# One order of work for each engine, and a gate by tanh, in an attention and feed-forward kernel

### Which function is being tuned?

```python
x = L0_attn_x                                        # (4, 1024, 256) f32
x = x + layernorm(attn(layernorm(x)))
x = x + layernorm(ffn(layernorm(x)))

# attn: 16 heads of 16, 4 key and value heads, rotary angles, causal
q, k, v = x @ Wq + bq, x @ Wk + bk, x @ Wv + bv
attn = softmax(where(causal, rope(q) @ rope(k).T, -inf)) * 256 ** -0.5
return (attn @ v) @ Wo + bo

# ffn: hidden width 704, weights quantised to -1, 0, 1
hidden = sigmoid(x @ quantize(w1).T) * (x @ quantize(w2).T)
return hidden @ quantize(w3).T
```

### What was edited?

The functions that made the one list are gone. In their place stand strings of letters, one letter for a step and one string for each engine and stage (start, a whole batch, the last batch); the n-th use of a letter is the n-th step of that kind. The steps themselves keep their work. In the gate, sigmoid(a) * b becomes (tanh(a / 2) + 1) * b, with the half taken into the scale of the second weight matrix.

```diff
-GROUP_MAXIMA = (0.0, 0.94)
-PROJECT_TO = 0.45
-KEYS_AFTER = 3
-EARLY_MAXIMA = 0.4
-EARLY_FROM = 0.2
-OUT_FROM = (0.45, 0.5)
-OUT_TO = 0.95
-TAIL_MAXIMA = (0.0, 0.8)
-
-MID_PRODUCTS = (1, 1, 1, 1, 1, 1, 1, 1, 1, 1, 0)
-MID_MAXIMA = (0, 0, 0, 0, 0, 0, 0, 0, 1, 2, 3)
-DOWN_LAG = 3
-LAST_PARTS = (3, 16)
 A_BANKS = 3
...
-def batch_steps(more):
...
-    products = [x for k in range(1, HT) for x in up_tile(k)[:2]]
-    mid, gated, nexts = [], up_tile(0)[2:], nexts[n_early:]
-    for stage, n, m in zip(turned_back(1, 1) + staged(range(CB, NT), OUT_STAGES), MID_PRODUCTS, MID_MAXIMA):
-        take, products = products[:n], products[n:]
-        mid += spread([(1, x) for x in stage], [x for _, x in take], 0.1, 0.6)
-        mid += gated
-        gated = [x for _, (name, *k) in take if name == "up_other" for x in up_tile(k[0])[2:]]
-        mid += [(0, x) for x in nexts[:m]]
-        nexts = nexts[m:]
...
-WHOLE, LAST = batch_steps(True), batch_steps(False)
-
-START = ([(0, x) for x in PROJECT + [("total",), ("turn_keys",), ("quantise", 0), ("quantise", 1)]]
-         + spread([(1, ("max", 0, u)) for u in range(NA)],
-                  [("turn_weights", n) for n in range(2 * KT)] + [("quantise", 2)]
-                  + [("turn_weights", n) for n in range(2 * KT, 3 * KT)], 0.1, 0.9)
-         + [(0, ("split", 0)), (0, ("turn_queries_max", 0))])
-START = [x for _, x in START]
...
+KINDS = {"s": "score", "v": "values", "m": "max", "i": "split", "Q": "turn_queries", "q": "turn_queries_max", "k":
+         "keep_values", "t": "turn_out", "n": "normal", "b": "turn_back", "w": "times_wo", "y":
+         "y_spread", "Z": "y_mean", "r": "residual", "a": "add_x", "x": "x1_spread", "X": "x1_mean", "c":
+         "scaled", "h": "split_x", "T": "turn_x1", "G": "up_gate", "O": "up_other", "g": "gate", "p":
+         "parts", "d": "down", "D": "down_mean", "f": "finish", "A": "stats_x", "B": "mean_x", "C":
+         "norm_x", "E": "turn_x", "P": "project", "R": "rotated", "K": "turn_keys", "M": "max_next", "I":
+         "split_next", "N": "turn_next_max", "o": "total", "z": "quantise", "W": "turn_weights"}
+
+
+def numbered(n):
...
+SCALAR_STEPS = {"values": [(g, qd) for g in range(NG) for qd in ENDS]}
+GPSIMD_STEPS = {"score": [(g, qd, GH - 1) for g in range(NG) for qd in DIAGONAL], "project": [(0,)]}
+
+
+def ordered(letters, steps, some={}):
+    taken, out = {}, []
+    for c in "".join(letters):
+        n = taken[c] = taken.get(c, -1) + 1
+        out.append((KINDS[c], *(steps | some)[KINDS[c]][n]))
+    return out
+
+
+TENSOR_START = ordered((
+    "EEPEPEPEPEPEPEPoPKmmmWmmmmmWmmmmmmWmmmmmmmmmmmmmmWmmmmmmmmWWq"), START_STEPS)
+TENSOR_WHOLE = ordered((
+    "smmsssmQmssmsmmvmssmsmmssmsvsssmmsmsssmmsmvvmssmmvmmsssmmvsmmssmmssmsmvmssmmstssmmmsssvvsssmmsmsqsvm"
+    "ssmssmmssvvsmssmmmsssmvssmmmsssvssmssmmvvsmsmsmssmmtsmmssvmsssmQmmsssmmvmmstsmmsssvvsssmmmsssqmvsssm"
+    "mmsssmsvmssmmssvvmmsssvssmmssvssmmsstssmmsvvssmmmssbsmmvvsmssbmsmsmmssmsvssmmmssvmmsstsmssvssEvEsssP"
+    "qvvEPEPEsssPEsssPssEPssstEsPsssPsssvvvvsstKbvsswssswMsssMwsssMMswsssvsssvsssvTMssvssTssMsvMMvTMvMTtM"
+    "GbMMwOwMGwMOwGOGOGTOGTMOMMTMTMMGOGMOGMMdOMdMMGOMMGOGMOMMdMMdMMddNdd"), STEPS)
+TENSOR_LAST = ordered((
+    "ssmsssmsmsmsmvmssmmvssmmsssmmsssmssmmssmvvmssmmsmQmsmssmvmmmsvmmsssmmtsmmssmvmsmmsssmmsvsmsssvssqssv"
+    "mmssmvvmssmsmmstssmmsvsssmvsssmmssmQmssvmsmmssvmmsssmmtvsmmsssmmsmsvsmssmsmmvmsssmmmsssvssvssqmssvvm"
+    "ssmmsssmmvmssmsmvssmmmsstmssvssmssmsmsmsvvbmsssmmmbssmmsvsmsmmssmvmssmmmssmsvmsssmmstsvsssvsssqvssss"
+    "sssvvsssvssstssvsssssvvssstbssswsswssswvsswsssvssssvsssvsssTvssTssvvvTtTbGwwOwwGOGOGOGOTGTTTOGOGOGdO"
+    "dGOGOdGOddddd"), STEPS)
+
+SCALAR_START = ordered((
+    "EEEEEEEPPEPPPPKWWWWWWq"), START_STEPS, SCALAR_STEPS)
+SCALAR_WHOLE = ordered((
+    "sssssssQsssssssssssssvsssssssssssssssssssssssssqssssssssssvsssssssssssssssssvssssssQssssssssssssssqs"
+    "ssssssssssvssssssssssssssssvsssbsssssssssbsssssssssEssssEqvEEEsssEsssssEssssEssssssvssKbssssssssssss"
+    "sssssshhssssTsssssshThTvTbgpggphphggTThhpTTgpgpgpgppgpggppN"), STEPS, SCALAR_STEPS)
+SCALAR_LAST = ordered((
+    "ssssssssssssssssssssssvssssssQssssssssssssssssssqssssvsssssssssssssssQsssssvsssssssssssssssssssssssq"
+    "sssssssvssssssssssssssssvbssssssssssbssssssssssssssssqsssssssvsssssssssssssvsssbssssssssssssssssshss"
+    "sshTssssssThhvTTbgpgpgghhppThThTgTgppgggpppggppgp"), STEPS, SCALAR_STEPS)
+
+VECTOR_START = ordered((
+    "PPRRPPRRPPRRPPRRozzmmmmmmmmmmmmmmmzmmmmmmmmmmmmmmmmmmmmmi"), START_STEPS)
+VECTOR_WHOLE = ordered((
+    "mmmmmmmmmmmmmmmmmmmmmmmmmmmmmmmmmmmmtinmmmAmmmmAAmmmmmmmmAmmmmmmmmmtmmAnmmmmmmmmtmmniBmmmmmmmmCmmmmm"
+    "CmmCmmtmmnmmAAmmmAmBmmmmmCmmmmmtmniCCCCPRPPRRPPRRtPPRnPRRtnwyZwyMZMrrwaaxxXwXyyZZccMMrraaxXxXMcMcMMM"
+    "MtnMMMwygZwyZrarwaxgXxwXyyZZcMrgcraaxxXXgMccMMMMggMMgMMMdgMDgMMfdgDMMfgMgMMdDMMfdMDMdfDIdDffdDdDff"), STEPS)
+VECTOR_LAST = ordered((
+    "mmmmmmmmmmmmmmmmmmmmmmmmmmmmmmmmmmmmitnmmmmmmmmmmmmmtnmmmmmmmmmmmtmmmmnmmmmmmmmimmmmmmmmmmmmmtmmmnmm"
+    "mmmmmmmmmmmmmmmmmmtnitntnwyZwyrZawxryawZyxZXXrracaxxXXccctnwyZwyrZgwyrZawaxxXXgryaZgccxrXagxXccggggd"
+    "DgdDgffgdDgdDffdDdfDfdDdDff"), STEPS)
+
+GPSIMD_START = ordered((
+    "P"), START_STEPS, GPSIMD_STEPS)
+GPSIMD_WHOLE = ordered((
+    "ssksssssssssssssBsssssBssssPssssZZXXZZhsshXXshshZZpXXZZhphXXhhpppppDppDfpppDfDffDDffDDff"), STEPS, GPSIMD_STEPS)
+GPSIMD_LAST = ordered((
+    "sssssssssssksssssssssssssssssZZZZXXshXXhssshhZZpZXXpZhhXXhhppppppDDpfppfDpDffDDffDDff"), STEPS, GPSIMD_STEPS)
 
 
 X_STEPS = ("turn_queries", "turn_queries_max", "turn_out", "turn_back", "times_wo")
-X_ORDERS = [[x for x in order if x[0] in X_STEPS] for order in (WHOLE, LAST)]
+X_ORDERS = [[x for x in order if x[0] in X_STEPS] for order in (TENSOR_WHOLE, TENSOR_LAST)]
 assert X_ORDERS[0] == X_ORDERS[1]
...
-        def run(do, b, nxt):
-
-            for name, *args in (LAST if nxt is None else WHOLE):
+        def run(do, order, b, nxt):
+
+            for name, *args in order:
                 if name in do:
                     do[name](b, *args)
                 elif name in do["next"]:
                     do["next"][name](nxt, *args)
 
-        def run_start(do):
-            for name, *args in START:
+        def run_start(do, order):
+            for name, *args in order:
                 if name in do:
                     do[name](0, *args)
 
...
                 act.wait_ge(gate_done, FROM + b * NK + max(0, k - 1))
-                nc.scalar.activation(sg[:, k % 2, :], psF[:, k % 2, :], ACT.Sigmoid,
-                                     scale=1.0 / XS).then_inc(sig_done, 1)
+                nc.scalar.activation(sg[:, k % 2, :], psF[:, k % 2, :], ACT.Tanh,
+                                     scale=0.5 / XS).then_inc(sig_done, 1)
 
...
                     dst, src = w3T[:, :, k * P:(k + 1) * P], src.rearrange("p (h d) -> p h d", d=P)
-                nc.scalar.activation(dst, src, copy).then_inc(wt_ready, 1)
+
+                nc.scalar.activation(dst, src, copy, scale=0.5 * HS / XS if i == 1 else 1.0).then_inc(wt_ready, 1)
...
                 dve.wait_ge(lo_ready, FROM + b * NK + max(0, k - 1))
-                nc.vector.scalar_tensor_tensor(out=gt[:, k % 2, :], in0=psF[:, 2 + k % 2, :], scalar=HS / XS,
-                                               in1=sg[:, k % 2, :], op0=ALU.mult, op1=ALU.mult).then_inc(gate_done, 1)
+                nc.vector.scalar_tensor_tensor(out=gt[:, k % 2, :], in0=sg[:, k % 2, :], scalar=1.0,
+                                               in1=psF[:, 2 + k % 2, :], op0=ALU.add, op1=ALU.mult).then_inc(gate_done, 1)
```

More of the change, by code:

```diff
@@ L67, in max_bank @@
     return n % A_BANKS, NA + max(0, n - A_BANKS + 1)
[L70 to L106, removed]
@@ L109, in staged @@
[L109 to L124, removed]
@@ L127, in up_tile @@
-def up_tile(k):
-    return [(4, ("up_gate", k)), (4, ("up_other", k)), (0, ("gate", k))] + ([(0, ("parts", k - 1))] if k else [])
-STATS = [x for h in range(2) for x in [("stats_x", t) for t in range(h * CB, h * CB + CB)] + [("mean_x", h)]]
-def batch_steps(more):
[L139 to L162, removed]
-    products = [x for k in range(1, HT) for x in up_tile(k)[:2]]
-    mid, gated, nexts = [], up_tile(0)[2:], nexts[n_early:]
-    for stage, n, m in zip(turned_back(1, 1) + staged(range(CB, NT), OUT_STAGES), MID_PRODUCTS, MID_MAXIMA):
-        take, products = products[:n], products[n:]
-        mid += spread([(1, x) for x in stage], [x for _, x in take], 0.1, 0.6)
-        mid += gated
-        gated = [x for _, (name, *k) in take if name == "up_other" for x in up_tile(k[0])[2:]]
-        mid += [(0, x) for x in nexts[:m]]
-        nexts = nexts[m:]
[L174 to L191, removed]
@@ L194 @@
-WHOLE, LAST = batch_steps(True), batch_steps(False)
-START = ([(0, x) for x in PROJECT + [("total",), ("turn_keys",), ("quantise", 0), ("quantise", 1)]]
-         + spread([(1, ("max", 0, u)) for u in range(NA)],
```

(48 more changed lines are left out.)

### What did one profiled run look like?

How to read it: one execution, slowest core, us unless ns; L and a number is a source line. 1 busy time by engine, 2 the same in 40 slices (tenths; PEclk the granted TensorE clock), 3 DMA queues, 4 the chain that set the end, 5 groups by cost and what they waited for, 6 DMA issues and landing times. The chain is left out here.

```text
span 900.6 us, 16947 instructions
## 1 busy us (share of the span) xinstructions
PE 752.6 (84%) x4742; PEld 350.5 (39%) x4742; DVE 643.8 (71%) x1357; ACT 500.9 (56%) x1070; POOL 276.9 (31%) x473
## 2 busy tenths in 40 slices
PE   3669999987687999987877899998778799998775
PEld 1323334542343334353334343444234433433333
DVE  5997889665785898767477678966578688755454
ACT  4417777654433787674342667756433378776441
POOL 2001221213554112114255222121355511113366
PEclk9778999999899999999989999999989999999969
DMA  5130000010004000001001300001000200000001
GB/s 192 38 103 1 2 1 2 1 36 13 1 13 131 3 1 2 1 8 30 12 1 37 108 2 1 2 1 36 13 1 7 88 1 1 1 1 2 0 1 48
DMA packets 19714, 21.24 MB, mean 24 GB/s; under 512 B 2721, under 2 KB 17313, under 8 KB 19617
## 3 DMA queue, kind: packets, MB, share of 16 engines
q1 hardware_dynamic: 19616, 20.06, 7.3%
HBM read 11.67 MB, written 4.19 MB: 18 GB/s over the span
## 5 line engine op out<-in xcount | busy, mean ns | idle before, releaser
L900 DVE TENSOR_REDUCE pmax<-psA 128x4 f32<-128x512 f32 x576 | 363.5, 683 | 86.8 <-PE psA L542 43.5
L748 ACT ACTIVATE probs<-psF 128x512 f32<-128x512 f32 (+3 forms) x768 | 325.6, 498 | 145.7 <-PE psF L560 141.9
L539 PE MATMUL psA<-kpad,qta 128*128 128x512 bf16 x576 | 225.5, 400 | 29.2 <-DVE pmax L900 23.7
L560 PE MATMUL psF<-qtb,kpad 128*128 128x512 bf16 (+3 forms) x768 | 225.7, 333 | 18.5 <-ACT qtb L737 5.8
L1094 POOL TENSOR_SCALAR_AFFINE_SELECT probs<-probs 128x512 f32<-128x512 f32 x128 | 86.4, 675 | 374.2 <-ACT probs L748 374.2
L560 PEld LDWEIGHTS psF<-qtb,kpad 128*128 128x128 bf16 x768 | 73.2, 98 | 112.0 <-ACT probs L748 51.4
L539 PEld LDWEIGHTS psA<-kpad,qta 128*128 128x128 bf16 x576 | 55.9, 99 | 151.1 <-DVE pmax L900 106.3
L583 PE MATMUL psF<-probs,vones 128*32 128x512 f32 (+3 forms) x1152 | 108.8, 493 | 0.1
L1117 POOL TENSOR_TENSOR probs<-gt,probs 128x512 f16<-128x512 f32 x48 | 55.6, 1159 | 62.2 <-ACT probs L792 62.2
L1063 POOL TENSOR_TENSOR rt<-ve,neghalf 128x1 f32<-128x1 f32 (+1 forms) x104 | 62.0, 596 | 8.7
L1061 POOL TENSOR_SCALAR ve<-mv 128x1 f32<-128x1 f32 (+1 forms) x104 | 20.5, 197 | 135.0 <-DVE mv L948 86.0
(11 more groups left out here) (99 smaller groups left out, 831.7 us busy)
## 6 DMA issues: line engine op xcount, KB each, us to landing
x_pre<-in_L_attn_x SPq DMA_DIRECT2D x8, 512.0 KB, 4.4
kpad<-ktall SPq DMA_DIRECT2D x64, 64.0 KB, 2.0
x_res<-in_L_attn_x SPq DMA_DIRECT2D x4, 1024.0 KB, 8.2
out<-outb SPq DMA_DIRECT2D x32, 128.0 KB, 1.7
probs<-in_L_ffn_w SPq DMA_DIRECT2D x2, 640.0 KB, 7.6
probs<-in_L_ffn_w SPq DMA_DIRECT2D x1, 704.0 KB, 8.2
wqkv<-in_L_attn_Wq SPq DMA_DIRECT2D x1, 256.0 KB, 4.6
wo<-in_L_attn_Wo SPq DMA_DIRECT2D x1, 256.0 KB, 7.8
```

Of the source, the lines that this page charges most:

```text
L539: mm = nc.tensor.matmul(psA[:, bank, :], qta[:, g % 2, qi * P:(qi + 1) * P], kpad[:, g, :, j * P:(j + 1) * P], start=True, stop=(j < qi))
L560: nc.tensor.matmul(psF[:, U % S_BANKS, 0:CH - skip], kpad[:, g, h, j * P:(j + 1) * P], qtb[:, g % 2, c * CH + skip:(c + 1) * CH], start=Tr ...
L748: nc.scalar.activation(probs[:, Q % RING, h, 0:n], psF[:, U % S_BANKS, 0:n], ACT.Exp).then_inc(exp_done, 1)
L900: nc.vector.tensor_reduce(pmax[:, qi, :, j], psA[:, max_bank(g, u, banks)[0], :].rearrange("p (h k) -> p h k", h=GH), AX.X, ALU.max).then_ ...
```

### What were the times without the change?

| what | before |
|---|---|
| median of 3 runs | 903.42 us (901.89 to 903.95) |
| the profiled execution | 902.45 us, span 900.6 us |
| TensorE matmul busy | 752.6 us, 84% |
| VectorE busy | 643.8 us, 71% |
| ScalarE busy | 500.9 us, 56% |
| GpSimd busy | 276.9 us, 31% |
| mean granted clock of TensorE | 0.953 of full speed |

### What happened to the run time?

New time over old: 0.8919, so faster.

| | before | after |
|---|---|---|
| median | 902.98 us (4 runs) | 805.07 us (803.91 to 807.2, 4 runs) |
| span of the profiled execution | 900.6 us | 802.2 us |
| TensorE busy | 752.6 us, 84% | 723.9 us, 90% |
| VectorE busy | 643.8 us, 71% | 646.6 us, 81% |
| granted clock of TensorE, mean | 0.953 | 0.979 |

The ratio is 0.8919, 95% interval 0.8897 to 0.894: 98 us less, with the same 4742 matmul records.

What follows compares the result with a forecast made beforehand. The prediction took TensorE to bound the attention stretches and the layernorm chains to pace the joints. From 903.4 us it took 13.5 (joints), 1.5 (last batch) and 2 (tanh), giving 886.4 us; predicted 886, range 866 to 902.

Steps and rivals of the forecast that it cites:

- The joint between batches: Where one batch ends and the next begins: new order gains 4.5 us of roughly 22 us idle, 13.5 us for three.
- chains of two layernorms: In the joints: they set the pace, as transposes wait for low halves from GpSimd, 7.8 us in one joint.
- The clock's dip in the joint: In the joints: granted clock dips to 0.72 in a slice with 5.32 us of TensorE work; no gain counted.
- A wait of one need not hold the next chain: In the joints: VectorE takes its tiny layernorm steps in another order than TensorE's work; part of the 4.5 us per joint.
- Attention was said to have at most 7 us per 100 us: Attention stretches: TensorE is the bound, arithmetic unchanged, so a new order finds at most 7 us in any; none counted.
- the seven stretches that the prediction named: The attention stretches where fixed per-engine orders might cost 3 us more each.
- The last batch was given 1.5 us: Last batch: new order gains 1.5 us; its tail is a serial chain that stays.
- The start: nothing: Start of the kernel: it keeps nearly its order, so no gain.
- Tanh: eight loads gone, 2 us: Gate on ScalarE: one table for tanh and exp removes eight loads, 10.2 us, mostly in idle time; 2 us counted.
- The other side, orders that wait in attention,: Rival, attention: in-order engines wait for late inputs, 3 us more in each of seven stretches, 907 us; chance of slower 0.09.

### Why was the prediction wrong?

The kernel got 98 us faster (902.98 to 805.07 us), where 17 us were forecast. **The main cause** is the new order of work from the last group of heads to the end of the batch, which fills the idle time of TensorE there: with that part alone put back the kernel took 881.15 us, 76 us more. With the order of attention ahead of it put back alone it took 830.74 us, 26 us more. (One run each; in the stages that keep an order they repeat the other kernels to some tenths of a microsecond.)

- **The joint between batches was forecast to give 4.5 us of some 22 us idle.** This is the step that failed. From the head of the last group to the next batch, in the second batch, the kernel before took 108.6 us and the new one takes 91.9 us. TensorE's idle time there fell from 20.7 to 7.1 us, two thirds of it; the granted clock from the copy of the turned keys to the next batch rose from 0.92 to 0.98. Another 5 us per batch lie just behind, in the first stage of the next batch, where the end of the feed-forward part still runs (41.3 us with this part put back, 36.3 with the new orders). Seeing the chains of two layernorms, the prediction took them as a pace that had to stay. They were latencies to be filled: ScalarE's wait for the scaled rows went from 67.6 to 8.7 us, and TensorE's for the low halves from 30.3 to 4.1. Which steps of the order do it was not isolated. By the two orders, 28 score products per whole batch instead of 21 stand behind the turned keys, and the layernorm steps of two blocks go through VectorE and GpSimd together.
- **The clock's dip in the joint was named, and no term was put on it.** The mean granted clock rose from 0.953 to 0.979. It has two levels, 1.2 and 2.4 GHz: TensorE was busy at the lower one for 64 us before and 25 us after, 58 us with the joint put back and 26 us with attention put back. At the lower level products of 512 columns start 0.43 us apart, as these two of the kernel before do, and 0.22 us at the upper:

```profile
455.79 0.64 PE L539 MATMUL psA<-kpad,qta 128*128 128x512 bf16 x1
456.22 0.64 PE L542 MATMUL psA<-maskb,identb 128*128 128x512 bf16 x1
```

  Half of the 39 us between 64 and 25 is an estimate of what the clock gave back: up to 20 of the 98 us, most of it by the joint. The fall of TensorE's idle time, from 148.0 to 78.3 us, is 70 of them.
- **"A wait of one need not hold the next chain"** was the right mechanism, on one engine. With VectorE and ScalarE held to TensorE's sequence the kernel took 837.78 us, with only ScalarE held 807.47 us. So some 30 us hang on VectorE's own order, about 10 us at each joint, and nothing measurable on ScalarE's. The other two thirds need no freedom of these two: they come from a better sequence that TensorE, VectorE and ScalarE could all follow (GpSimd kept its own new order).
- **Attention was said to have at most 7 us per 100 us, and no term was put on it.** It gave 26 us in four batches, under 4 us for each of the seven stretches that the prediction named, so the bound held; to put nothing was the error. TensorE's idle time was read as all that a new order could find. But busy time itself fell, from 752.6 to 723.9 us with the same matmuls, and not by the clock alone. Between the heads of the second and the fourth group of one batch, at a granted clock of 1.00 in both kernels, TensorE idled 2.6 us before, and the stretch became 3.5 us shorter (63.7 to 60.2) with 13 more matmuls in it. A product of 512 columns is recorded as 0.38 us long (the profile models the ends of matmuls), yet the next one can start 0.21 us after it; when its weight load is held by a wait, the overlap is lost and part of the lost time is counted as busy. One such place in the trace before:

```profile
324.53 0.38 PE L539 MATMUL psA<-kpad,qta 128*128 128x512 bf16 x1
324.79 0.39 PE L560 MATMUL psF<-qtb,kpad 128*128 128x512 bf16 x1
325.37 0.10 PEld L539 LDWEIGHTS psA<-kpad,qta 128*128 128x128 bf16 x1 [0.49 <-DVE pmax L900]
325.38 0.39 PE L539 MATMUL psA<-kpad,qta 128*128 128x512 bf16 x1 [0.20 <-DVE pmax L900]
325.61 0.38 PE L542 MATMUL psA<-maskb,identb 128*128 128x512 bf16 x1
```

  The third product starts 0.59 us after the second, 0.38 more than the usual spacing: its weight load waited for a reduction, and only 0.20 us of it show as idle of TensorE. Part of attention's gain is that maxima of the next group now run across the group boundary: with them held back there the kernel took 813.96 us, 9 us more. The pace inside a group is argued for the rest, not shown.
- **The last batch was given 1.5 us.** It gave 23 us, 11 before its last group and 12 behind. From the head of its last group to the end TensorE idled 25.5 us before and 17.7 after: much of the tail stayed, but the stretch in front of it had idle time like the other joints.
- **The start: nothing.** Right; the first group begins at 68.29 us before and 68.23 after.
- **Tanh: eight loads gone, 2 us.** All eight went (one load of 1.28 us is left), and with the sigmoid back the kernel took 806.69 us against 805.07, a difference within the intervals. So the loads cost nothing that can be told; the 2 us that were counted lie within the same noise, and where the loads are hidden was not shown. By the Trainium skill, page "ScalarE: Activation LUTs", section "Table sets: the hidden batching unit", tanh comes with the set of exp; the trace agrees, with one load in place of nine. The same page of the Trainium skill, section "What ACT_TABLE_LOAD costs", puts a switch of the set at about 2.66 us, of which about 1283 ns is the load itself. The trace records each load at 1.283 us.
- **The other side, orders that wait in attention,** didn't come: that stretch between the heads of the second and the fourth group went from 63.7 to 60.2 us, with TensorE busy throughout.

### What carries over to other kernels?

Where a stage is a chain of short steps between engines, count its idle time as something to be filled with independent work, and expect much of it back if there is enough such work; don't take the chain for the pace. Let VectorE's order depart from TensorE's where a step's input comes late: that alone was 30 us here. And don't read a TensorE that is 95% busy as 5% from its limit; look at the spacing of matmul starts and at the weight loads that wait, and price the stretches at the lower clock, since filling idle time there gave clock back too.

### What did the runs show of the hardware that was not expected?

- The record of a matmul hides waiting: starts of 512-column products stand 0.21 to 0.22 us apart when nothing holds them, at a granted clock of 1.00 (the level of 2.4 GHz), though each is recorded for 0.38 us. At the lower level (1.2 GHz) they stand 0.43 us apart and are recorded for 0.64.
- Idle time in the joint goes with a lower clock. Windows of 8 us before, in the second joint (length; busy us of TensorE, its weight loads, VectorE, ScalarE and GpSimd, each with its count of instructions in brackets; granted clock, DMA share, GB/s):

```profile
442.00:450.00 8.00, 6.13 (x28) 3.47 (x25) 6.44 (x19) 1.38 (x3) 4.51 (x11) 1.00 0.00 0
450.00:458.00 8.00, 3.87 (x18) 1.77 (x19) 6.55 (x15) 2.98 (x8) 6.02 (x12) 0.78 0.01 2
458.00:466.00 8.00, 6.48 (x29) 2.72 (x28) 5.91 (x10) 3.71 (x7) 3.35 (x4) 0.80 0.00 0
```

  The slice with 3.87 us of work, in which TensorE stood for 3.0 us on end, has a mean of 0.78, a mix of the two levels, and the next has 0.80 although TensorE works 6.48 us of it. With the new orders one such slice is left in this joint: 8 us with 5.43 us of work, at 0.79. With VectorE and ScalarE held to TensorE's sequence the stretch from the turned keys to the next batch ran at a mean of 0.94, against 0.98 with the new orders, with 2.9 us more busy time and 6.9 us more idle time.
- Stages repeat across kernels to some hundredths of a microsecond: from the head of the second group to that of the third it took 27.83, 27.84 and 27.89 us in three kernels that share its order on TensorE.
